# One core, cross-attention and mixture of experts: no query projection, ScalarE work spread, overflow in the sixth expert, 48 home products of 128 columns

### Which function is being tuned?

```python
# x (8, 128, 128), ctx (8, 120, 128), all f32; 8 experts, hidden 512, top 2
xn = layernorm(x)
Q, K, V = xn @ Wq + bq, ctx @ Wk + bk, ctx @ Wv + bv
x = x + softmax(Q @ K.T / sqrt(128)) @ V          # per batch entry
t = layernorm(x).reshape(1024, 128)
scores = t @ gate_w.T                              # (1024, 8)
top_vals, top_idx = top_k(scores, 2)
w = softmax(top_vals)
for e in range(8):                                 # for the tokens that chose e
    h = silu(t @ w1[e].T) * (t @ w3[e].T)
    y += w[:, e] * (h @ w2[e].T)
x = x + y
```

### What was edited?

The weight products Wk Wq^T and the two bias vectors that go with them are formed once at the start (`small_products`), so keys are projected by the folded matrix, the scores take the turned normalised x directly, and the products and evictions of the queries go; the bias term that remains is added to the score banks by `score_biases`. The second half of x is loaded by the other queue, and the context takes its place. Fewer filler products (`keep_busy`) stand in front and before the first gather. ScalarE's high weight parts and the weighting of the first experts' rows are placed elsewhere, two copies move to VectorE. The overflow loop and its preparation move from the eighth expert (`LAST`) to the sixth (`OVE`). In the home products the low half is accumulated into the same 128 columns as the high half, 48 products of 128 columns in place of 24 of 256, four additions in place of eight; the table is read back in two loads in place of four.

```diff
             sp.dma_start(grp(x_sb, 0), grp(xv, 0)).then_inc(s_x[0], 16)
-            sp.dma_start(grp(x_sb, 1), grp(xv, 1)).then_inc(s_x[1], 16)
+            cv = ctxT.rearrange("d (b c) -> d b c", b=B)
+            sp.dma_start(grp(ctxT_sb, 0), grp(cv, 0)).then_inc(s_ctx[0], 16)
+            sp.dma_start(grp(ctxT_sb, 1), grp(cv, 1)).then_inc(s_ctx[1], 16)
             half = E * H // 2
...
             sp.wait_ge(s_landed, 1)
-            for q in range(B // 2):
-                sp.dma_start(quarter(part, q), quarter(part_rows, q)).then_inc(s_part[q], 16)
+            for g in range(G):
+                sp.dma_start(grp(part, g), grp(part_rows, g)).then_inc(s_part[g], 16)
             store(sp, (0, 2))
...
+            def overflow_out():
+                n = overflow_steps(pool)
+                with pool.Fori(0, n) as i:
+                    pool.wait_ge(s_ovy, i + 1)
+                    pool.sem_inc(s_ovgo, 1)
+                    nc.gpsimd.indirect_dma_start(
+                        parts[:, :], bass.IndirectOffsetOnAxis(ap=ov_id[:, 0:1], axis=0), ov_y[:, :],
+                        None).then_inc(s_ovput, 16)
+                    pool.wait_ge(s_ovput, 16 * i + 16)
+                    pool.sem_inc(s_ovid, 1)
             pool.wait_ge(s_cleared, 16)
             for e in range(LAST):
+                if e == OVE:
+                    overflow_out()
                 for k in range(KT):
...
             for p in range(NY):
...
         def _(act):
+            def copy_wqk():
+                act.wait_ge(s_small_mm, 1)
+                nc.scalar.activation(wqk[:, :], ps_small[:, 0:WG + E], ACT.Copy).then_inc(s_wqk, 1)
+                act.wait_ge(s_wqk, 1)
+                act.wait_ge(s_ones, 2)
+                nc.scalar.activation(bias_w[:, :], ones_f[:, :], ACT.Copy, scale=wqk[:, WB:WB + 1]).then_inc(s_biasw, 1)
             def copy_kT(g):
                 act.wait_ge(s_k, g + 1)
-                nc.scalar.activation(grp(kT, g), ps_k[:, 0:TG * C], ACT.Identity,
-                                     bias=bk_sb[:, 0:1]).then_inc(s_kT, 1)
+                nc.scalar.activation(grp(kT, g), ps_keys[g][:, 0:TG * C], ACT.Identity,
+                                     bias=wqk[:, WU:WU + 1]).then_inc(s_kT, 1)
...
                 nc.scalar.activation(grp(xnT, g), ps_xn[g][:, :], ACT.Copy).then_inc(s_xnT, 1)
-            def copy_qT(g):
-                act.wait_ge(s_q, g + 1)
-                nc.scalar.activation(grp(qT, g), ps_q[g][:, :], ACT.Identity,
-                                     bias=bq_sb[:, 0:1]).then_inc(s_qT, 1)
...
-            cv = ctxT.rearrange("d (b c) -> d b c", b=B)
             act.dma_start(small_sb[:, :], small).then_inc(s_small, 16)
-            act.dma_start(grp(ctxT_sb, 0), grp(cv, 0)).then_inc(s_ctx[0], 16)
-            act.dma_start(grp(ctxT_sb, 1), grp(cv, 1)).then_inc(s_ctx[1], 16)
+            act.dma_start(grp(x_sb, 1), grp(x.rearrange("b s d -> s b d"), 1)).then_inc(s_x[1], 16)
             act.dma_start(bv_sb[:, :], bv.rearrange("(o d) -> o d", o=1).broadcast_to([P, D])).then_inc(s_bv, 16)
...
             act.wait_ge(s_small, 16)
+            copy_wqk()
             copy_kT(0)
+            copy_kT(1)
+            copy_xnT(0)
             copy_v(0)
-            copy_xnT(0)
-            copy_qT(0)
-            copy_xnT(1)
-            copy_kT(1)
             softmax(0)
-            copy_pT(0)
             softmax(1)
...
             exp_of_difference(1)
-            high_parts(2, 8)
             act.wait_ge(s_warm, 1)
             nc.scalar.activation(warm[:, :], zeros8[:, 0:1], ACT.Silu).then_inc(s_warm, 1)
+            high_parts(2, 6)
...
                     silu(HC * e + c)
-                    if c % 2 == 0 and e + 4 < E:
-                        high_parts(2 * (e + 4) + c // 2, 2 * (e + 4) + c // 2 + 1)
+                    if e < 3:
+                        at = 6 + HC * e + c
+                        high_parts(at, min(at + 1, 2 * E))
                     if c == 1 and 0 < e <= KP:
...
                         copy_rows(e - 1)
-                    if c == 1 and e == LAST:
+                    if c == 1 and e == OVE:
                         overflow_hidden()
...
                         copy_xgT(e + 1)
-                    if e == KP and c < KP:
-                        weigh_raw(c)
+                    if e == KP - 1 and c == 3:
+                        weigh_raw(0)
+                    if e == KP and c in (0, 2):
+                        weigh_raw(1 + c // 2)
...
             dve_.memset(ones[:, :], 1.0).then_inc(s_ones, 1)
-            dve_.memset(mean_of[:, :], 1.0 / P).then_inc(s_ones, 1)
+            dve_.memset(ones_f[:, :], 1.0).then_inc(s_ones, 1)
             dve_.memset(member[:, B, :], 0.0).then_inc(s_zero, 1)
...
             normalise(1)
-            dve.wait_ge(s_mean, 1)
-            dve_.tensor_tensor(gate_w[:, :], gwT_sb, ps_mean, ALU.subtract).then_inc(s_gatew, 1)
+            dve.wait_ge(s_wqk, 1)
+            dve_.scalar_tensor_tensor(out=gate_w[:, :], in0=wqk[:, WG:], scalar=-1.0 / D, in1=gwT_sb, op0=ALU.mult,
+                                      op1=ALU.add).then_inc(s_gatew, 1)
+            dve.wait_ge(s_turn, 2)
+            dve_.tensor_copy(grp(xnT, 1), ps_xn[1][:, :].rearrange("p (t s) -> p t s", t=TG)).then_inc(s_xnT, 1)
             row_max(0)
-            dve.wait_ge(s_q, 2)
-            dve_.tensor_scalar(grp(qT, 1), ps_q[1][:, :].rearrange("p (t s) -> p t s", t=TG), bq_sb[:, 0:1], None,
-                               ALU.add).then_inc(s_qT, 1)
             row_max(1)
             row_sum(0)
+            dve.wait_ge(s_pTp, 1)
+            dve_.tensor_copy(grp(pT, 0), ps_pT[0:C, :].rearrange("p (t s) -> p t s", t=TG)).then_inc(s_pT, 1)
             dve.wait_ge(s_v, 2)
...
             pair_weights(0)
-            low_parts(0, 1)
             shifts(1)
...
             low_rows(1)
-            low_parts(1, 2)
+            low_parts(0, 2)
             pair_weights(1)
...
                 for c in range(HC):
-                    if e == LAST and c == 1:
+                    if e == OVE and c == 1:
                         overflow_rows()
...
                         overflow_experts()
+                    if e == 3 and c == 2:
+                        overflow_passed()
                     if e == 3 and c == 3:
-                        overflow_passed()
                         overflow_sums()
-                    if e == 4 and c == 3:
                         overflow_lack()
+                    if e == 4 and c == 0:
                         overflow_lanes()
-                    if e == 5 and c == 2:
+                    if e == 4 and c == 1:
                         overflow_weights()
+                    if e == 4 and c == 2:
+                        dve_.memset(ov_y[:, :], 0.0).then_inc(s_ovzero, 1)
                     if e == 5 and c == 3:
                         homes(0)
-                    if e == 6 and c == 2:
-                        dve_.memset(ov_y[:, :], 0.0).then_inc(s_ovzero, 1)
                     if e == 6 and c == 3:
...
             for q in range(B // 2):
-                dve.wait_ge(s_homed, q + 1)
-                for h in range(2):
-                    if h:
-                        dve.wait_ge(s_own, 2 * q + 1)
-                    dve_.tensor_tensor(quarter(x1, q), quarter(x1, q),
-                                       ps_home[q][:, :].rearrange("p (t h d) -> p t h d", t=2, h=2)[:, :, h, :],
-                                       ALU.add).then_inc(s_own, 1)
+                if q % 2 == 0:
+                    dve.wait_ge(s_homed, q // 2 + 1)
+                at = q % 2 * 2 * D
+                dve_.tensor_tensor(quarter(x1, q), quarter(x1, q),
+                                   ps_home[q // 2][:, at:at + 2 * D].rearrange("p (t d) -> p t d", t=2),
+                                   ALU.add).then_inc(s_own, 1)
...
+            def small_products():
+                pe.wait_ge(s_small, 16)
+                pe.wait_ge(s_ones, 2)
+                mm(ps_small[:, 0:D], wkT_sb, wqT_sb, start=True, stop=True)
+                mm(ps_small[:, WB:WB + 1], wkT_sb, bq_sb, start=True, stop=True)
+                mm(ps_small[:, WU:WU + 1], wqT_sb, bk_sb, start=True, stop=True)
+                mm(ps_small[:, WG:WG + E], ones_f[:, :], gwT_sb, start=True, stop=True).then_inc(s_small_mm, 1)
             def keys(g):
-                if g:
-                    pe.wait_ge(s_kT, g)
-                else:
-                    pe.wait_ge(s_small, 16)
+                pe.wait_ge(s_wqk, 1)
                 pe.wait_ge(s_ctx[g], 16)
-                mm(ps_k[:, 0:TG * C], wk_sb, grp(ctxT_sb, g), start=True, stop=True).then_inc(s_k, 1)
+                mm(ps_keys[g][:, 0:TG * C], wqk[:, 0:D], grp(ctxT_sb, g), start=True, stop=True).then_inc(s_k, 1)
+            def score_biases(g):
+                pe.wait_ge(s_biasw, 1)
+                mm(ps_s[g][:, 0:TG * C], bias_w[:, :], grp(ctxT_sb, g), start=True, stop=False)
...
```

(111 more changed lines are left out.)

### What does the profiler show before the change?

The page is one execution under the profiler, slowest core; times in us unless marked ns, Lnnn a source line. Parts: engine busy times, 40 slices in busy tenths (PEclk is TensorE's granted clock), DMA queues, the critical chain, the costliest instruction groups (busy, mean ns, idle before and its releaser), DMA issues.

```text
span 102.7 us, 1808 instructions
## 1 busy us (share of the span) xinstructions
PE 85.9 (84%) x536; PEld 68.8 (67%) x536; DVE 69.6 (68%) x241; ACT 52.7 (51%) x137; POOL 52.0 (51%) x74
## 2 busy tenths in 40 slices
PE   5997977997549779989989999999999996998500
PEld 2355656785025678869969987898999883797500
DVE  5298085689999649749738654698668782515990
ACT  0506626949399945057138589574755544122000
POOL 6449671040387777777300037777777745610230
PEclk9999999999556999999999999999999999999996
DMA  1999699999981011121168001111112310106715
GB/s 24 325 420 397 250 434 393 284 314 412 351 252 65 26 52 52 52 59 52 52 185 262 23 6 45 38 38 38 38 48 64 106 38 24 43 26 141 267 37 167
DMA packets 9705, 15.16 MB, mean 148 GB/s; under 512 B 1152, under 2 KB 7808, under 8 KB 8928
## 3 DMA queue, kind: packets, MB, share of 16 engines
q1 hardware_dynamic: 7360, 11.86, 34.3%
q0 software_dynamic: 1216, 2.17, 7.1%
q10 hardware_dynamic: 1120, 1.02, 3.1%
HBM read 10.09 MB, written 4.95 MB: 147 GB/s over the span
## 4 chain that ended last, share of the span: by engine, by line
PE 64%; DVE 19%; issue 7%; ACT 6%; DVEq 1%; ACTq 0%
PE bank L1128 10%; PE bank L1036 10%; PE bank L1094 9%; PE bank L1096 7%; PE bank L1095 7%; PE bank L1078 3%; PE bank L1082 3%; DVE x L913 3%; PE bank L1121 2%; DVE x L642 2%; PE bank L986 2%; PE bank L1138 2%; PE bank L938 2%; DVE stats L603 2%; ACT qT L538 2%
## 5 line engine op out<-in xcount | busy, mean ns | idle before, releaser
L1094 PE MATMUL bank<-xgT,w_hi 128*128 128x288 f32 x64 | 23.1, 361 | 2.6 <-issue 1.4
L381 POOL DMA_INDIRECT expert_rows<-tok,slot x16 | 16.7, 1042 | 5.5 <-issue 5.5
L389 POOL DMA_INDIRECT parts<-qT,xg x12 | 11.8, 986 | 14.6 <-ACT qT L538 11.6
L1096 PE MATMUL bank<-xgT,w_hi 128*128 128x288 f32 x64 | 18.9, 296 | 0.0
L524 ACT ACTIVATE xn<-bank 128x288 f32<-128x288 f32 x32 | 13.1, 409 | 11.3 <-PE bank L1096 11.2
L1095 PE MATMUL bank<-xgT,w_lo 128*128 128x288 f32 x64 | 18.8, 294 | 0.0
L829 DVE TENSOR_TENSOR kT<-bank,xn 128x288 f32<-128x288 f32 x24 | 10.9, 455 | 7.9 <-ACT xn L524 7.6
L1094 PEld LDWEIGHTS bank<-xgT,w_hi 128*128 128x128 f32 x64 | 12.1, 188 | 5.4 <-DVE xgT L821 2.6
L1128 PE MATMUL bank<-kT,w_sb 128*128 128x288 f32 x42 | 13.6, 405 | 0.0
L1036 PE MATMUL bank<-ones 128*128 128x512 bf16 x36 | 12.4, 504 | 1.2 <-DVE mean_of L593 1.2
L1095 PEld LDWEIGHTS bank<-xgT,w_lo 128*128 128x128 f32 x64 | 12.1, 190 | 0.5
(11 more groups left out here) (171 smaller groups left out, 166.0 us busy)
## 6 DMA issues: line engine op xcount, KB each, us to landing
w_sb<-in_w1T SPq DMA_DIRECT2D x2, 1024.0 KB, 10.1
w_sb<-in_w3T SPq DMA_DIRECT2D x2, 1024.0 KB, 12.4
w_sb<-in_w2T SPq DMA_DIRECT2D x2, 1024.0 KB, 21.1
expert_rows<-xg SPq DMA_DIRECT2D x1, 1179.0 KB, 19.3
xg<-expert_rows SPq DMA_DIRECT2D x8, 147.4 KB, 3.1
parts<-zeros SPq DMA_DIRECT2D x1, 1024.0 KB, 24.1
w_sb<-parts SPq DMA_DIRECT2D x4, 256.0 KB, 3.9
x_sb<-in_x SPq DMA_DIRECT2D x2, 256.0 KB, 4.5
```

The lines of the kernel that those rows point to most:

```text
L381: nc.gpsimd.indirect_dma_start(expert_rows[:, :], bass.IndirectOffsetOnAxis(ap=slot[:, c, t:t + 1], axis=0), tok[:, c, t, :], None).then_i ...
L389: nc.gpsimd.indirect_dma_start(parts[:, :], bass.IndirectOffsetOnAxis(ap=xg[:, e, k, D:D + 1].bitcast(U32), axis=0), y_sb[e % NY][0:L, k * ...
L1094: mm(ps[:, 0:CAP], w_hi[k][:, at], xT[:, 1, :], start=True, stop=False)
L1096: return mm(ps[:, 0:CAP], w_hi[k][:, at], xT[:, 0, :], start=False, stop=True)
```

### How long did it take before?

| | before |
|---|---|
| median of 3 runs | 104.62 us (104.56 to 105.92) |
| profiled execution | 104.45 us, span 102.7 us |
| TensorE products | 85.9 us busy, 84% of the span |
| TensorE weight loads | 68.8 us, 67% |
| VectorE | 69.6 us, 68% |
| ScalarE | 52.7 us, 51% |
| GpSimd | 52.0 us, 51% |
| chain that ended last | TensorE 64%, VectorE 19%, issue 7%, ScalarE 6% |
| mean granted TensorE clock | 0.957 |

### What was predicted before the run?

A chain through all engines bounds the front, TensorE from 36.6 us, then TensorE, VectorE and the store the end. 104.62 - 2.7 (upstream) + 0 (overflow) + 2.0 (end) = 103.9 us; range 101.9 to 108.6 us.

### Faster or slower?

Change in run time: +2.6%.

| | before | changed |
|---|---|---|
| median | 104.64 us (104.35 to 105.98 and one of 129.57, 10 runs) | 109.13 us (106.52 to 110.18, 10 runs) |
| ratio, 95% interval | 1 | 1.026 [1.017, 1.035] |
| profiled execution | 104.45 us, span 102.7 us | 109.02 us, span 107.2 us |
| mean granted TensorE clock | 0.957 | 0.890 |
| first up product (an expert's first weight product) | 36.57 us | 37.01 us |

The ratio is taken over the runs near each kernel's fastest, the median over all; the changed kernel's runs lie far apart, with granted clocks from 0.902 to 0.937 and the profiled execution near their median, so both are given throughout.

What follows compares the result with a forecast made beforehand.

Steps and rivals of the forecast that it cites:

- Sum upstream: -2.7 us: Before the home products: 1.5 us gained up to the router, 0.7 us there, 0.5 us off the fourth expert's stall.
- The overflow step keeps its length in the sixth expert: 0: Overflow step moved from the eighth expert to the sixth: claimed to take as long there, no time gained or lost.
- ScalarE's spread: Fourth expert: spreading ScalarE's work was to take 0.5 us off the stall there.
- End: +2.0 us: Home products to finish: 48 narrow products at 0.12 us, 5.8 against 3.3 us, +2.5 us; VectorE gets 0.2 us back.
- eight products: Front: products of only 8 columns, each behind a 128x128 4-byte weight load, took 0.96 us, so a load sets 0.12 us.
- The strongest way to slower: Home products at f32 pace, 0.245 us each, 48 taking 11.8 us; kernel 108.5 us; chance of slower 0.32.

### Why was the prediction wrong?

The prediction was 103.9 us, no change that counts, from 2.7 us gained in front of the experts and in the fourth, nothing lost by the moved overflow step, and 2.0 us lost at the end. Measured were 109.13 us and, on another chip, 109.67, against 104.6 to 104.7.

**Main cause.** Two parts of the change, the overflow step moved to the sixth expert and the cut fillers, each cost more than 2 us by the medians, the narrow products 1 us more, and the new front gave back only 1.2 us. Put together step by step, the change reads so (medians, each against the kernel before on its own chip): new front and ScalarE's order, with all fillers, -1.15 us (103.55 us); with the overflow step in the sixth expert too +1.34 us (106.00), so that move costs 2.5 us; with the 48 narrow products too +2.38 us (106.75), so they cost 1.0 us there; with the fillers cut as well, which is the change as it is, +4.5 and +5.0 us (109.13 and 109.67), so cutting them costs 2.1 to 2.6 us.

These shares hold for this order of steps, because the parts overlap: the narrow products cost 2.45 us alone on the kernel before, 1.0 us on top of the moved overflow step. The traces show what overlaps. With the overflow step moved and the wide products kept, VectorE's last additions wait for the table; with the narrow products they wait for TensorE anyway (in the changed kernel its last product ends at 101.80 us, GpSimd's addition of the table's halves at 100.84).

Held against the profiled execution of the changed kernel, the prediction's terms missed by 2.6, 1.0 and 1.6 us: up to the first up product 0.44 us were lost in place of 2.2 gained, from there to the first home product 0.51 lost in place of 0.5 gained, from there to the last addition 3.62 lost in place of 2.0.

- **"Sum upstream: -2.7 us" failed where it took the fillers for dead time and put the loss of TensorE's clock at nothing.** Fillers are products whose result nobody reads; the prediction counted 0.7 us for fewer of them before the first gather and for work moved behind it, and 1.5 us for the queries that go. With the fillers cut, the granted clock was 0.57 from 8 to 12 us and 0.50 to 0.53 from 28 to 36 us; the first gather began 1.6 us earlier and took 4.56 instead of 2.12 us. The first up product came 0.44 us later instead of about 2 us earlier. The size of the gain was wrong too: with the fillers of before the first up product came at 35.43, 35.47 and 36.35 us in three profiled executions, instead of 36.57, so the new front gives 0.2 to 1.1 us, not 2.2. The order of the keys may have a part in it: the second key product, put ahead of the turned rows, waits for the context (0.7 to 1.8 us in four of the five profiled executions of the new front with 8 fillers in front; not at all in the three with 16), and in those four the clock falls there. No run put the keys alone back, so this share is open.
- **"The overflow step keeps its length in the sixth expert: 0" failed.** With the wide products and the fillers of before, the step in the sixth expert gave a ratio of 1.011 [1.006, 1.015], back in the eighth 0.990 [0.986, 0.995]. The traces of these two kernels show three pieces. The loads of the step's weights go out at the same time in both (the last at 71.04 and 71.02 us); in the sixth expert TensorE stands 1.20 us for them, in the eighth they have long landed, and the first home product comes 0.6 us later for the move. A step in the eighth expert also gave the seventh's scattered rows time to land: the read of the table went out 1.16 us before the first home product, without it 0.69 us behind it, and the chain that ended last went through the scatter, the read (3.73 us) and GpSimd's additions, 0.7 us longer from the first home product to the last addition. From there to the end it took 0.4 us longer, with the last additions and stores spread out. That is the whole 1.75 us between the two profiled executions (104.84 and 103.09 us); the rest of the 2.5 is a spread between the runs of the first kernel (104.84 to 105.04 and 105.99 to 106.35) that no trace here explains.
- **ScalarE's spread held.** From the first expert's rows turned out (TensorE's transposes) to the fourth's took 19.87 us instead of 20.50: 0.6 us, 0.5 predicted.
- **"End: +2.0 us" was right in its mechanism and too small.** On the kernel before, the 48 narrow products alone cost 2.45 us. At full clock one takes 0.112 us, where the prediction had 0.12 by the weight load, and 48 products of twice the columns took 5.98 us, hardly more than 5.64. (The prediction's "eight products" of 8 columns are eight records of four f32 products, two each; the 0.12 us for a load stands.) The Trainium skill, on the page "TensorE: Matmul & The Clock Gate", section "LDWEIGHTS (loading the stationary operand)", has the load's time go by its columns and not by the rows it contracts; an estimate from its formula for 128 columns is 107 ns, and the trace agrees, with 0.112 us for 96 rows. What the sum left out was the clock: in the changed kernel it fell during the products, to 0.213 us each, so that they took 7.68 us where they took 5.64 at a clock that held, and the end grew by 3.6 us in the profiled execution.
- **The strongest way to slower, products at the pace of f32 ones (0.245 us), did not come about.** The time it gave, 108.5 us, was near by luck, by other causes; its own terms (11.8 us for the products in place of 5.8) add up to 109.9.

How sure the fillers' share is depends on the measure. With the 24 wide products, all runs with the fillers (104.84 to 106.35 us) are faster than all without (106.83 to 109.38), and the ratio goes from 1.025 [1.014, 1.036] to 1.011 [1.006, 1.015]. With the 48 narrow ones the medians differ by 2.1 to 2.6 us, but the ratio is 1.026 or 1.049 without them and 1.027 with them. Cut alone from the kernel before, they cost nothing by the ratio (1.000) and 0.8 us by the median. That they go with the clock is seen in every profiled execution: the mean granted clock from 0 to 45 us was 0.92 to 0.96 in the five kernels with all fillers, old front or new, and 0.85 to 0.89 in the six with fewer. Which of the two groups of fillers, those in front or those before the gather, does it stayed open.

### What carries over to other kernels?

Take filler products for dead time only after looking at the granted clock of the stretch behind them: with fewer of them the first gather here ran at half clock and took 4.56 us instead of 2.12. Splitting a product into two of half the columns buys nothing when each must load its weights: a product with a load of 128 columns took 0.11 to 0.12 us at full clock, whether 128 or 256 columns were streamed. When a step moves off the end, look for what it had been hiding there: here a scatter and its read back became the end.

### What the hardware did that was not expected

The clock fell while TensorE was not idle. In the five profiled executions with 48 home products of 128 columns it fell to half between 2.9 and 5.3 us after the first of them: in three in their midst, in the two that have all fillers only as the last product ran. In the six with products of 256 columns it held to the last; five of these six end within 3.4 us, so the one with 48 wide products, 5.98 us at full clock, is the comparison that counts. The Trainium skill, on the page "TensorE: Matmul & The Clock Gate", section "What's actually happening", ties the gate to how busy TensorE has been of late; here products and weight loads stood back to back from the first home product on, and yet the clock fell. Why it did stayed open.
